# Layer 1 of a two-layer kernel: y summed over the state once for both steps of a unit, and the x projection in two matmuls

**Profile.** The page is one execution under the profiler, slowest core; times in us unless marked ns, Lnnn a source line. Parts: engine busy times, 40 slices in busy tenths (PEclk is TensorE's granted clock), DMA queues, the critical chain, the costliest instruction groups (busy, mean ns, idle before and its releaser), DMA issues.

```text
span 31205.5 us, 1063977 instructions
## 1 busy us (share of the span) xinstructions
PE 29499.7 (95%) x437486; PEld 11409.7 (37%) x437486; DVE 27691.9 (89%) x18447; ACT 23949.0 (77%) x37630; POOL 25850.6 (83%) x13288
## 2 busy tenths in 40 slices
PE   8999899999999999999999999999999999999999
PEld 2333333333333333333333333333333333333333
DVE  7888799989989899989999999999998989999998
ACT  4555688778878878778878787878887878887887
POOL 0000599999999999999999999999999999999999
PEclk9999999999999999999999999999999999999999
DMA  3333344444444444444444444444444444444444
GB/s 82 88 88 79 79 100 99 100 99 100 100 100 100 99 100 100 101 98 101 99 101 99 102 98 101 100 102 98 103 98 101 99 101 99 103 98 102 98 102 90
DMA packets 3822186, 3048.53 MB, mean 98 GB/s; under 512 B 2184849, under 2 KB 2987793, under 8 KB 3796945
## 3 DMA queue, kind: packets, MB, share of 16 engines
q1 hardware_dynamic: 3809888, 2910.77, 44.2%
q0 software_dynamic: 8560, 77.41, 0.7%
HBM read 2325.71 MB, written 449.58 MB: 89 GB/s over the span
## 4 chain that ended last, share of the span: by engine, by line
PE 28%; POOL 26%; issue 18%; DVE 7%; ACT 6%; DMA 3%; SPq 1%; POOLq 0%; ACTq 0%; DVEq 0%
POOL state L942 21%; PE dbu L1032 10%; PE pp L1129 6%; PE yb L1054 5%; DVE state L1478 5%; POOL dd L949 3%; ACT state L1259 3%; DMA cc<-cd 2%; DVE dg L1468 2%; PE pp L1103 2%; PE pp L1092 1%; POOL dd L962 1%; POOL yf L978 1%; PE pp L1123 1%; ACT ye L1284 1%
## 5 line engine op out<-in xcount | busy, mean ns | idle before, releaser
L942 POOL TENSOR_TENSOR state<-state,cc 128x1024 f32<-128x1024 f32 x9408 | 22044.9, 2373 | 1586.5 <-DVE state L1478 1366.0
L1478 DVE TENSOR_TENSOR_SCAN state<-state,dbu 128x1024 f32<-128x1024 f32 x9408 | 21060.6, 2271 | 2266.4 <-PE dbu L1032 2022.2
L1259 ACT ACTIVATE state<-dl,a_neg 128x512 f32<-128x512 f32 x18816 | 12253.9, 711 | 26.1 <-DMA dl<-dlx 1.2
L1032 PE MATMUL dbu<-dg,du_t 64*32 64x256 f32 x301056 | 10377.9, 383 | 758.7 <-DVE state L1478 661.9
L1032 PEld LDWEIGHTS dbu<-dg,du_t 64*32 64x32 f32 x301056 | 4765.7, 106 | 7121.7 <-issue 6026.0
L1054 PE MATMUL yb<-state,mask 128*32 128x256 f32 x75264 | 6026.8, 392 | 34.5 <-ACT ye L1358 29.9
L1468 DVE TENSOR_TENSOR dg<-b_t,mask_q 128x1024 f32<-128x1024 f32 x3136 | 3759.0, 1199 | 41.2 <-PE b_t L1071 41.2
L1054 PEld LDWEIGHTS yb<-state,mask 128*32 128x32 f32 x75264 | 1484.6, 108 | 3916.5 <-issue 3488.6
L229 POOL DMA_DIRECT2D act_d<-acted x32 | 16.2, 507 | 3214.4 <-DVE mixed L489 2906.3
L1129 PE MATMUL pp<-sp_a,minus 128*128 128x512 f32 x2352 | 1322.2, 644 | 509.3 <-ACT ye L1284 197.8
L1340 ACT ACTIVATE sp_y<-pp 128x512 f32<-128x512 f32 x1176 | 699.1, 594 | 1404.7 <-PE pp L1129 1404.7
(11 more groups left out here) (171 smaller groups left out, 26576.2 us busy)
## 6 DMA issues: line engine op xcount, KB each, us to landing
dl<-dlx SPq DMA_DIRECT2D x4704, 256.0 KB, 4.6
cc<-cd SPq DMA_DIRECT2D x3136, 256.0 KB, 6.3
dlx<-dd SPq DMA_DIRECT2D x1176, 256.0 KB, 2.0
shifted<-in_x SPq DMA_DIRECT2D x384, 392.0 KB, 12.5
xs<-ye SPq DMA_DIRECT2D x1176, 112.0 KB, 2.9
xs<-ye SPq DMA_DIRECT2D x588, 128.0 KB, 2.9
image<-in_x SPq DMA_DIRECT2D x32, 1176.0 KB, 24.5
act_d<-acted POOLq DMA_DIRECT2D x32, 1176.0 KB, 9.1
```

The source lines that it names most:

```text
L942: nc.gpsimd.tensor_tensor(its, its, cc[:, h, s, :], ALU.mult).then_inc(hc_done, 1)
L1032: last = nc.tensor.matmul(dst[:, :, TQ * e:TQ * e + TQ], du_t[its, j, col:col + JC], dg[its, h, 2 * k + s, MG * TQ * g:MG * TQ * g + MG * ...
L1259: nc.scalar.activation(state[:, slot, :, m * WPX:m * WPX + WPX].rearrange("p (q k) t -> p q k t", k=2), by_place(dl[:, J // 2, 2 * h + J % ...
L1478: nc.vector.tensor_tensor_scan(its, its, dbu[p % 2][:], 0.0, ALU.mult, ALU.add).then_inc(scan_done, 1)
```

**Timings so far.**

- time, median of 3 runs: 31208.67 us (31193.47 to 31217.27)
- the profiled execution: 31207.2 us, span 31205.5 us
- busy over the span: PE 95%, VectorE 89%, ScalarE 77%, GpSimd 83%
- busy in the 142 us from 20000 us: PE 135.78, VectorE 129.43, ScalarE 114.23, GpSimd 133.04 us
- granted TensorE clock in that stretch: 1.00
- scans (48 a tile): 9408

**Reference program.**

```python
xz = xh @ in_proj_w                      # 96 -> 2 x 192 channels
xc, z = jnp.split(xz, 2, axis=-1)
xc = silu(depthwise_3x3(xc) + conv_b)    # "u" in the kernel
xs = stack([x0, x1, x0 reversed, x1 reversed])     # rows, columns, and both backwards
x_dbl = einsum('bkdl,kcd->bkcl', xs, x_proj_w)     # 192 -> 6 + 16 + 16: dts, Bs, Cs
delta = softplus(einsum('bkrl,kdr->bkdl', dts, dt_w) + dt_b)
# scan over l, state h of 16 numbers for each of 192 channels, in each direction k
h = h * exp(delta * A) + (delta * u) * B
y = einsum('bkdn,bkn->bkd', h, C)        # sum over the state
ys = ys + D * xs
y = layernorm(y0 + y1 + y2 + y3) * silu(z)
out = x + alpha * (h_in + y @ out_proj_w)
```

**Change tried.** The sum over the state is made once for a unit, after its second step, in four matmuls of 512 columns in place of four of 256 after each step; the semaphore `ysum_done` counts units. The convolution's output gets a fourth block beside its three: a copy of channel blocks 0 and 1 in 128 partitions. The SiLU goes over all four, and the x projection then takes one matmul with 128 rows and one with 64 in place of three with 64.

```diff
--- before.py
+++ after.py
@@ -605,10 +605,10 @@
 
         ye1 = sb("ye1", [128, 4, TOK])
         xi = ye1[:, 0:2, :]
-        pre = ye1[:, 0:3, :]
+        pre = ye1[:, 0:4, :]
         xs = sb("xs", [C, 2 * NJ, TOK])
 
-        u = sb("u", [128, NJ, TOK])
+        u = sb("u", [128, NJ + 1, TOK])
         xd = sb("xd", [128, 2, TOK])
         sp_r = sb("sp_r", [128, TOK])
         sp_a = sb("sp_a", [128, TOK])
@@ -772,7 +772,7 @@
                                      dt_b[k, rows].rearrange("(a c) -> a c", a=1))
                                 for first_row, col, n in ((0, top, RK), (RK, top + ROW_B, NS),
                                                           (RK + NS, top + ROW_C, NS)):
-                                    load(xp_l[0:JB, f, j, col:col + n],
+                                    load(xp_l[JB * (j % 2):JB * (j % 2) + JB, f, j // 2, col:col + n],
                                          xproj_w[k, first_row:first_row + n, rows].rearrange("r c -> c r"))
                 assert len(loads) == N_WLOADS
 
@@ -1041,19 +1041,16 @@
 
                 def sum_states(T, p):
 
-                    f, J, h, slot, s = unit(p)
+                    f, J, h, slot, _ = unit(p)
                     bank = yb[J % 2]
                     pe.wait_ge(hc_done, T * STEPS1 + p + 1)
-                    if s == 0 and h == 0 and (later(T) or 6 * f + J > 1):
+                    if h == 0 and (later(T) or 6 * f + J > 1):
                         pe.wait_ge(ye_done, T * (2 * NJC) + 6 * f + J - 1)
-                    at = 128 * (1 - s if h else s)
                     for m in range(MG):
-                        src = state[:, slot, WPS * s:WPS * s + WPS, m * WPX:m * WPX + WPX].rearrange(
-                            "p (v k) t -> p k v t", k=2)
-                        dst = halves(bank[JC * m:JC * m + JC, :])[:, :, at:at + 128].rearrange("p k (v t) -> p k v t", t=WPX)
-                        last = nc.tensor.matmul(dst, mask[:], src[:, ::-1, ::-1, ::-1] if h else src,
-                                                start=h == 0 and s == 0, stop=h == 1 and s == 1)
-                    if f == 0 and h == 0 and s == 1:
+                        src = state[:, slot, :, m * WPX:m * WPX + WPX].rearrange("p (q k) t -> p k q t", k=2)
+                        last = nc.tensor.matmul(bank[JC * m:JC * m + JC, :].rearrange("p (k q t) -> p k q t", k=2, t=WPX),
+                                                mask[:], src[:, ::-1, ::-1, ::-1] if h else src, start=h == 0, stop=h == 1)
+                    if f == 0 and h == 0:
                         for m in range(MG):
                             its = slice(128 * m, 128 * m + 128)
                             last = nc.tensor.matmul(bank[JC * m:JC * m + JC, its],
@@ -1108,8 +1105,8 @@
                 def x_dbl(b, f):
                     free_bank(b, f"xd{f}")
                     pe.wait_ge(u_done, b + 2)
-                    for j in range(NJ):
-                        last = nc.tensor.matmul(pp[:], xp_l[0:JB, f, j, :], u[0:JB, j, :], start=j == 0, stop=j == NJ - 1)
+                    nc.tensor.matmul(pp[:], xp_l[:, f, 0, :], u[:, NJ, :], start=True, stop=False)
+                    last = nc.tensor.matmul(pp[:], xp_l[0:JB, f, 1, :], u[0:JB, 2, :], start=False, stop=True)
                     last.then_inc(pp_ready, 1)
 
                 def gate_in(b, part):
@@ -1211,7 +1208,7 @@
                         done = b if p >= LAG else b - 1
                         if has(T):
                             inputs(T, q, 0)
-                        if has(done):
+                        if has(done) and (p - LAG) % 2:
                             sum_states(done, (p - LAG) % STEPS1)
                         if has(T) and NE > 1:
                             first_halves_written(T, q)
@@ -1253,7 +1250,7 @@
                     if p % SPP % 8 == 0:
                         act.wait_ge(dl_in[J // 2], (T * 2 + f + 1) * DUPS)
                     if s == 0 and (later(T) or U >= NSLOT):
-                        act.wait_ge(ysum_done, (T * UNITS + U - NSLOT) * 2 + 2)
+                        act.wait_ge(ysum_done, T * UNITS + U - NSLOT + 1)
                     k = f + 2 * h
                     for m in (2 * s, 2 * s + 1):
                         nc.scalar.activation(state[:, slot, :, m * WPX:m * WPX + WPX].rearrange(
@@ -1283,13 +1280,15 @@
                         nc.scalar.activation(pre[0:JB, j, :], pp[rows, :], ACT.Identity, bias=cbias[rows, part:part + 1])
                         last = nc.scalar.activation(pre[JB:128, j, :], rev(pp[rows, :], TOK), ACT.Identity,
                                                     bias=cbias[rows, part:part + 1])
+                    if part == 0:
+                        last = nc.scalar.activation(pre[:, NJ, :], pp[:], ACT.Identity, bias=cbias[:, 0:1])
                     last.then_inc(pp_read, 1)
 
                 def conv_silu(b):
                     act.wait_ge(pp_read, uses_before(b, "cv1") + 1)
                     if has(b) and later(b + 1):
                         act.wait_ge(hd_done, chain(b, 1, NJ - 1) + 1)
-                        act.wait_ge(ysum_done, (b * UNITS + PHASE_J.index(NJC - 1)) * 2 + 2)
+                        act.wait_ge(ysum_done, b * UNITS + PHASE_J.index(NJC - 1) + 1)
                     nc.scalar.activation(u[:], pre, ACT.Silu).then_inc(u_done, 1)
 
                 def gate_silu(b):
@@ -1349,7 +1348,7 @@
 
                 def y_bank(T, f, J):
 
-                    act.wait_ge(ysum_done, T * STEPS1 + SPP * f + 2 * (UPP - PHASE_J[::-1].index(J)))
+                    act.wait_ge(ysum_done, T * UNITS + UPP * f + UPP - PHASE_J[::-1].index(J))
                     if f == 1 and J == 0 and has(T + 1):
                         act.wait_ge(shifts, (T + 2) * SHIFTS)
                     if f == 0:
```

**Outcome.** New time over old: 0.9948, so faster.

The changed kernel takes 31043.05 us (median of 5 runs, 31035.46 to 31055.58) against 31207.38 us for the kernel before (31193.47 to 31217.27, two runs more than in the table above): a ratio of 0.9948, 95% interval 0.9934 to 0.9961. That is 164 us less, 0.84 us for each of the 196 tiles; the forecast had 610 us.

A forecast was written before the change was run, and what follows sets the result against it. PE was taken to bind most of a tile, VectorE the rest. Projections 1.8 us plus sums 2.3 us less 1.0 us coming back gave net 3.1 us a tile, times 196 tiles 610 us: 30600 us, range 30330 to 30930.

The forecast's parts named there:

- The PE's relief: Layer 1, per tile: PE work saved by the new sums (3.4 us) and two x projections (1.8 us), together 5.2 us.
- the share of the relief that lies on the path: Layer 1, per tile: all 1.8 us of the projections and two thirds of the sums, 2.3 us, shorten the time.
- two thirds of the sums: Sums over the state in layer 1: of 3.4 us a tile saved on PE, 2.3 us counted as time won.
- all of the projection: The two x projections a tile: 0.92 us saved on each, all 1.8 us counted, as PE bounds that stretch.
- what comes back: ScalarE's extra copy of about 0.6 us before `pp` is free, longer SiLU, GpSimd binding more often: 1.0 us a tile lost.
- The first term: Sums over the state, made once a unit: two thirds of 3.4 us, 2.3 us a tile, counted as won.
- The copy: After the first convolution ScalarE makes one more copy, about 0.6 us, before `pp` is free; part of the 1.0 us.
- GpSimd, which the forecast feared: GpSimd, whose products wait for scans only 7 us a tile, holds state back and binds more often; part of 1.0 us.
- The strongest way to the other side: Lumped sums on heavy steps and the copy delaying `pp` idle VectorE 0.5 us a tile more: 31310 us; slower, chance 0.04.
- the lump on heavy steps: The sum, in one lump on every second step, falls on already heavy steps; part of the 31310 us case.

The follow-up runs named there:

- the x projection alone: Kernel before with the x projection in two matmuls and the fourth block of the convolution's output, sums still after each step: 31462.97 us, ratio 1.0092.

**Why the prediction was wrong.**

**The direction was right.** The forecast was 30600 us with a range from 30330 to 30930; the time is 31043 us, above the range. The change gains 164 us of the 610 that were forecast.

**The PE's relief was nearly right.** Forecast were 5.2 us a tile: 24 sums that save 0.14 us each, and a third of the 2.77 us of each of two projections. The sum came out as priced (0.99 us for two times 0.57). A projection saved 0.66 us, not 0.92. The trace has 4.35 us less PE work a tile, with some more time at half clock in it.

**The step that failed is the share of the relief that lies on the path.** The forecast counted two thirds of the sums (2.3 us a tile) and all of the projection as time won, since the PE binds in most of a tile, and took 1.0 us off for what comes back. The first term is the one that was furthest off: with the single sum alone, the projection left as it was, the kernel took 31086.74 us against 31179.91, which is 0.48 us a tile, although the PE's own work fell by 3.2 us. The projection in two matmuls adds to that some 0.3 us a tile, where the forecast had 1.8 less 1.0.

**The main cause is that the PE, relieved, waits for others.** Of the 4.35 us a tile of relief, 3.4 us came back as waits of the PE: 2.6 us more for the bank `pp` to be emptied (2.35 of it by ScalarE), 1.2 us more for VectorE's scans, 0.35 us less for the rest. With the sum gone from every second step the PE comes back to `pp` after the 1.02 us of `dbu` alone, where it had 1.59 us of work, and ScalarE isn't done; and as `dbu` has two buffers, it can't run ahead of the scans. Lumps are not the main thing: when the sums of the kernel before were cut short step by step, 3.4 us a tile of columns gave 0.81 us, 0.3 us more than the single sum. That the PE binds most of the tile was not wrong: VectorE's work cut by 8.5 us a tile gave nothing that could be measured (ratio 0.9993). But with that work cut the change gained 1.65 us a tile instead of 0.84, still a third of its relief; `pp` took back 3.0 us there, and the scans 0.75.

**The copy.** The forecast put the copy, the longer SiLU and GpSimd at 1.0 us together. On top of the single sum that was near: of 1.2 us a tile less PE work some 0.9 us came back. But it hung on the sum. The copy and the two-matmul projection with the sums as before made the kernel 0.92% slower, while the single sum alone made it 0.3% faster; together they are 0.52% faster. The copy holds `pp` after the first convolution 0.7 us longer (3.66 us in place of 2.96), and what of it the PE feels depends on the sum that stands there: it waits 1.01 us before, 1.29 us in the change, 1.72 us with the copy alone and 2.64 us with the change's sums moved one step on, which alone turns the gain of 0.52% into a loss of 1.24%. Of GpSimd, which the forecast feared, no more was seen after than before: the matmuls' weight loads waited 2.14 us a tile for it before and 0.88 us after.

**The strongest way to the other side was half seen.** It named the lump on heavy steps and the copy on `pp`. The copy is real; the lump on even steps is rather a help at the first convolution, where the PE has to wait anyway.

**The clock was not in it, and it was not the main cause.** The time at half clock from 4000 to 30000 us rose from 143 to 273 us, 59 of the 76 falls at one place, behind the PE's 1.7 us wait for a scan. VectorE bounds the tile there, and a fall costs little: tiles with one take 140.1 us in the median, tiles without 140.05. In the kernel with the copy alone a fall hits a stretch that the PE bounds and costs 1.9 us, in half of the tiles; that is more than half of its loss. With the change's sums moved one step on, 1.4 of the 2.6 us a tile that it loses against the change are PE work at the lower clock. The Trainium skill's page "TensorE: Matmul & The Clock Gate", in its section on psum-queue depth-cycling, says that a PE which idles briefly and often between groups of matmuls can swing between its two clock levels. The traces agree: granted clocks of 0.50 were measured behind waits of 1.7 and 2.6 us.

**A part of the gain came from elsewhere.** By the two traces, 69 of the 172 us lie in the first tile of each turn of the PE's loop over eight tiles (146.5 us before, 143.6 after), which the forecast didn't look at. That its shorter instruction stream is the reason wasn't tested.

**What to carry to other kernels.**

Two engines that wait for each other through one step of buffering are not "the bound one and the other": idle time of one that is put down to the other is no measure of what relief is worth, and here a relief of 4.35 us gave 0.9, and one of 8.5 us on the other side gave nothing. Ask of each step what the relieved engine waits for next; with one bank that is written and emptied in turn, work between two uses of it is often free cover for the reader, and taking it away or moving it by one step can cost more than it saves. Try the parts of a change apart: one of these two was a gain of 0.3% and the other a loss of 0.9% on its own, and together they gained 0.5%.

**What the runs showed that was not expected.**

- Moving the sums by one step, with not one instruction more or fewer in a tile, changed the time by 512 us (31043.05 and 31554.99 us), 1.6%. About half of it is the clock, the rest waits.
- TensorE's granted clock fell to 0.50 (1.2 GHz) behind waits of only 1.7 us, in about every second tile of the kernel with the x projection alone; the other tiles have the same wait at the same place and keep the full clock.
- Where the PE bounds the stretch such a fall cost 1.9 us a tile; behind a wait for VectorE it cost 0.1 us or less.
- Two matmuls of 512 columns with 128 and 64 rows take 2.11 us, three of 64 rows in one accumulation 2.77 us.
